# Two-layer graph network on one core: in layer 2, loads by halves of a body, and sums over features as one product and one reduction

**Profiler page.** How to read it: one execution, slowest core, us unless ns; L and a number is a source line. 1 busy time by engine, 2 the same in 40 slices (tenths; PEclk the granted TensorE clock), 3 DMA queues, 4 the chain that set the end, 5 groups by cost and what they waited for, 6 DMA issues and landing times. The chain is left out here.

```text
span 3194.0 us, 64915 instructions
## 1 busy us (share of the span) xinstructions
PE 2111.0 (66%) x13842; PEld 1707.7 (53%) x13842; DVE 2492.8 (78%) x12793; ACT 1622.5 (51%) x3531; POOL 2130.2 (67%) x2223
## 2 busy tenths in 40 slices
PE   1799999999988455555555555555555555555554
PEld 1577777777744455545454445445454444544553
DVE  6777777777736588878888888888788888888887
ACT  2565565565633454544454454545444544454454
POOL 3576766766710277777777777777777777777772
PEclk9999999999999776666766776676667766666666
DMA  8322222222210655555556555555555566556553
GB/s 143 90 71 68 74 69 67 74 68 70 71 56 21 209 167 163 156 168 165 159 158 170 163 159 162 169 163 157 166 164 162 156 170 162 161 158 169 163 159 102
DMA packets 357885, 425.07 MB, mean 133 GB/s; under 512 B 174163, under 2 KB 242141, under 8 KB 357740
## 3 DMA queue, kind: packets, MB, share of 16 engines
q0 software_dynamic: 103728, 266.13, 30.0%
q1 hardware_dynamic: 251800, 156.64, 18.7%
q10 hardware_dynamic: 2212, 0.60, 0.1%
HBM read 399.44 MB, written 23.70 MB: 132 GB/s over the span
## 5 line engine op out<-in xcount | busy, mean ns | idle before, releaser
L1454 POOL DMA_INDIRECT got<-rows,idx x1624 | 1547.6, 953 | 549.3 <-issue 504.2
L1623 PE MATMUL sum_ps<-whot,got 128*128 128x128 f32 x3264 | 677.6, 376 | 654.9 <-DVE whot L1466 586.9
L1623 PEld LDWEIGHTS sum_ps<-whot,got 128*128 128x128 f32 x3264 | 582.5, 268 | 742.8 <-DVE whot L1466 655.4
L1616 PE MATMUL er_ps<-win,hot_t 128*128 128x128 bf16 x4932 | 522.6, 283 | 280.8 <-ACT hot_t L1564 241.8
L768 POOL DMA_INDIRECT got<-x_rows,idx x532 | 539.1, 1013 | 250.5 <-issue 159.8
L1522 DVE CUSTOM_DVE_ANT_0 small_rows<-got,er_ps 128x128 f32<-128x128 f32 x1624 | 369.7, 283 | 379.3 <-DMA got<-rows,idx 352.7
L1616 PEld LDWEIGHTS er_ps<-win,hot_t 128*128 128x128 bf16 x4932 | 463.8, 132 | 322.0 <-ACT hot_t L1564 271.3
L923 ACT CAST work<-c_ps 128x318 bf16<-128x318 f32 x1092 | 455.6, 430 | 338.7 <-PE c_ps L999 326.9
L950 PE MATMUL span_ps<-x_parts,work 128*126 128x393 bf16 x2756 | 609.5, 330 | 0.0
L1466 DVE TENSOR_SCALAR whot<-iota_f,dl,w_s 128x128 f32<-128x128 f32 x1632 | 462.6, 359 | 3.4 <-ACT w_s L1569 3.4
L1597 ACT ACTIVATE small_rows<-er_ps 128x512 f32<-128x512 f32 x406 | 242.3, 597 | 375.6 <-DVE er_ps L1534 374.8
(11 more groups left out here) (240 smaller groups left out, 1845.1 us busy)
## 6 DMA issues: line engine op xcount, KB each, us to landing
work<-dst_row SPq DMA_DIRECT2D x413, 256.0 KB, 3.7
got<-rows,idx POOLq DMA_INDIRECT x1624
win<-parts SPq DMA_DIRECT2D x118, 96.0 KB
got<-x_rows,idx POOLq DMA_INDIRECT x532
idx<-src_rows SPq DMA_DIRECT2D x413, 2.0 KB
parts<-split SPq DMA_DIRECT2D x13, 384.0 KB, 6.8
x_rows<-x_parts SPq DMA_DIRECT2D x2, 2320.5 KB
rows<-nodes SPq DMA_DIRECT2D x13, 256.0 KB, 2.6
```

Source lines behind the costliest of these rows:

```text
L1454: pool.indirect_dma_start(got[:, c, i, :], None, rows, bass.IndirectOffsetOnAxis(ap=idx1[:, c, i:i + 1], axis=0)).then_inc(gathered[c], 16)
L1616: mm = pe.matmul(er_ps[:, c, i * D:(i + 1) * D], hot_t[:, c, i * P:(i + 1) * P], win[:, int(c >= HALF), part, :], start=(part == 0), stop= ...
L1623: mm = pe.matmul(sum_ps[:, 0:P], got[:, c, i, D:2 * D], whot[:, c, i, :], start=(c == 0 and i == 0), stop=(c == NS - 1 and i == STEP - 1))
```

**Starting point.**

| what | value |
|---|---|
| time, median of 3 runs | 3195.15 us (3192.82 to 3195.81) |
| the profiled execution | 3196.11 us, its span 3194.0 us |
| VectorE busy | 2492.8 us (78%) |
| GpSimd busy | 2130.2 us (67%) |
| TensorE busy | 2111.0 us (66%) |
| ScalarE busy | 1622.5 us (51%) |
| first load of `at_now` in the loop, and the last (58 of them, one for each body) | 1116.1 us, 3113.5 us |
| loads of `dst_b` | 413 of 256 KB, 3.7 us from issue to landing (3.1 to 5.9) |
| loads of `idx1` | 413 of 2 KB |
| ScalarE's waits for a load of `dst_b` | 171.4 us in 57 waits |

**Reference program.**

```python
proj = feat @ fc_weight.T
el = proj[src]
er = proj[dst]
e = jnp.sum(jax.nn.leaky_relu(el + er, 0.2) * a, axis=-1)
gate = jax.nn.sigmoid(jnp.sum(el * er, axis=-1))
w = jax.nn.sigmoid(e * gate)
msg = feat[src] * w[:, None]
neigh_sum = jax.ops.segment_sum(msg, dst, num_segments=N)
deg = jax.ops.segment_sum(jnp.ones_like(w), dst, num_segments=N)
neigh = neigh_sum / jnp.maximum(deg, 1.0)[:, None]
rst = (1.0 + eps[0]) * feat + neigh
```

**Modification.** Two things are changed in the loop of layer 2. The targets and the indices of a body are loaded in two pieces (chunks 0 to 2, and chunks 3 to 6) in place of seven, each with one semaphore; for each half SyncE waits for the gathers of its last chunk and reloads its indices, then for the last reading of its targets and reloads these, then for TensorE and reloads its window. And each sum over 128 features, of a chunk of 4 tiles, was four fused instructions that multiply and add up; it is now one product of 128x512 elements, a wait for it, and one `tensor_reduce` to 128x4.

```diff
-            idx_in = [sem(f"idx_in1_{c}") for c in range(NS)]
+            idx_in = [sem(f"idx_in1_{h}") for h in range(2)]
-            dst_in = [sem(f"dst_in1_{c}") for c in range(NS)]
+            dst_in = [sem(f"dst_in1_{h}") for h in range(2)]
+            q_ready = sem("q_ready")
+            e_ready = sem("e_ready")
+            half_of = ((0, HALF), (HALF, NS - HALF))
...
-                    def load_dst(c, col):
-                        sp.dma_start(dst_b[:, c, :],
-                                     dst_row[:, bass.ds(col * P + c * STEP * P, STEP * P)].to_broadcast([P, STEP * P])
-                                     ).then_inc(dst_in[c], 16)
-
-                    def load_idx(c, col):
-                        sp.dma_start(idx1[:, c, :], src_rows[:, bass.ds(col + c * STEP, STEP)]).then_inc(idx_in[c], 16)
+                    def load_dst(h, col):
+                        c, m = half_of[h]
+                        sp.dma_start(dst_b[:, c:c + m, :],
+                                     dst_row[:, bass.ds(col * P + c * STEP * P, m * STEP * P)
+                                             ].to_broadcast([P, m * STEP * P])).then_inc(dst_in[h], 16)
+
+                    def load_idx(h, col):
+                        c, m = half_of[h]
+                        sp.dma_start(idx1[:, c:c + m, :], src_rows[:, bass.ds(col + c * STEP, m * STEP)]
+                                     ).then_inc(idx_in[h], 16)
...
-                        for c in range(NS):
-                            if c in (0, HALF + 1):
-                                sp.wait_ge(er_done, NS * k + (HALF if c == 0 else NS) + 1)
-                                sp.sem_inc(body_begun, 1)
-                                load_window(c > 0, at_next)
+                        for h, c in ((0, HALF - 1), (1, NS - 1)):
+                            sp.wait_ge(gathered[c], 16 * STEP * k + 16 * STEP)
+                            sp.sem_inc(body_begun, 1)
+                            load_idx(h, col_next)
                             sp.wait_ge(apart_done, NS * k + c + 1)
                             sp.sem_inc(body_begun, 1)
-                            load_dst(c, col_next)
-                            sp.wait_ge(gathered[c], 16 * STEP * k + 16 * STEP)
+                            load_dst(h, col_next)
+                            sp.wait_ge(er_done, NS * k + c + 2)
                             sp.sem_inc(body_begun, 1)
-                            load_idx(c, col_next)
+                            load_window(h, at_next)
...
                         for c in range(NS):
-                            pool.wait_ge(idx_in[c], 16 * k + 16)
-                            pool.sem_inc(chunk_begun, 1)
+                            if c in (0, HALF):
+                                pool.wait_ge(idx_in[int(c > 0)], 16 * k + 16)
+                                pool.sem_inc(chunk_begun, 1)
...
                     def score(c, n):
                         dve.wait_ge(l_done, n + 3)
-                        for i in range(STEP):
-                            mm = dve.tensor_tensor_reduce(l_s[:, i, :], l_s[:, i, :], a_all[:], 1.0, 0.0,
-                                                          ALU.mult, ALU.add, e_s[:, c, i:i + 1])
-                        mm.then_inc(e_done, 1)
+                        dve.tensor_tensor(l_s[:], l_s[:], a_all[:].unsqueeze(1).to_broadcast([P, STEP, D]), ALU.mult
+                                          ).then_inc(e_ready, 1)
+                        dve.wait_ge(e_ready, n + 2)
+                        dve.tensor_reduce(e_s[:, c, :], l_s[:], AX.X, ALU.add).then_inc(e_done, 1)
...
-                            for i in range(STEP):
-                                mm = dve.tensor_tensor_reduce(pr_s[:, i, :], el[:, i, :], er[:, i, :], 1.0, 0.0,
-                                                              ALU.mult, ALU.add, q_s[:, c, i:i + 1])
-                            mm.then_inc(q_done, 1)
+                            dve.tensor_tensor(pr_s[:], el, er, ALU.mult).then_inc(q_ready, 1)
+                            dve.wait_ge(q_ready, n + 1)
+                            dve.tensor_reduce(q_s[:, c, :], pr_s[:], AX.X, ALU.add).then_inc(q_done, 1)
...
-                        act.wait_ge(dst_in[c], 16 * k + 16)
+                        act.wait_ge(dst_in[int(c >= HALF)], 16 * k + 16)
```

More of the change, by code:

```diff
@@ L1398, in _ @@
                     load_first(0)
-                    for c in range(NS):
-                        load_idx(c, col)
-                        load_dst(c, col)
+                    for h in range(2):
+                        load_idx(h, col)
+                        load_dst(h, col)
                     def store_parts(h, b):
@@ L1439, in _ @@
                         sp.wait_ge(win_in[h], bodies * 16 + 16)
-                    for c in range(NS):
-                        sp.wait_ge(dst_in[c], bodies * 16 + 16)
-                        sp.wait_ge(idx_in[c], bodies * 16 + 16)
+                    for h in range(2):
+                        sp.wait_ge(dst_in[h], bodies * 16 + 16)
+                        sp.wait_ge(idx_in[h], bodies * 16 + 16)
                     sp.sem_inc(body_begun, 1)
@@ L1580, in _ @@
                     for c in range(TURN):
-                        act.wait_ge(dst_in[c], 16)
+                        act.wait_ge(dst_in[int(c >= HALF)], 16)
                         act.wait_ge(less_done, 1)
```

**Forecast.** GpSimd's gathers bound layer 2 at 35.0 us a body; VectorE, growing to 35.6, was to become the bound. Some 35 us for that and 8 us for later loads made about 3238 us, range 3198 to 3290.

**Outcome.** Change in run time: +1.5%.

The kernel after the change takes 3241.71 us (median of 7, 3235.09 to 3245.69), the kernel before 3195.22 us (8 runs beside it, 3192.09 to 3195.81). The ratio is 1.0147, with a 95% interval of 1.0135 to 1.0158: 47 us slower.

The account below looks back on a forecast made before the run.

Parts of the forecast that it names:

- GpSimd's gathers bound the loop, 35.0 us a body: Layer 2 loop: GpSimd's issue of 28 gathers, 0.95 us each with 0.30 us ahead, takes 35.0 us a body.
- A wide pair takes 1.32 us in place of 0.84: One sum on VectorE: waited-for product 0.72 us plus reduction 0.60 us, 0.48 us more than four fused instructions.
- VectorE's own work is 28.9 us and becomes 35.6, above GpSimd's 35.0: Layer 2 body: two sums in each of seven chunks add 6.7 us, so VectorE becomes the bound.
- The late loads hide, 0.1 to 0.2 us a body: Targets issued later, the second half as one 1 MB load: most hides while gathers run ahead; 8 us in all.
- 35 us for a full VectorE: Layer 2 loop: with VectorE as the bound, 58 bodies grow by some 0.6 us each, 35 us in all.
- 8 us for loads: Layer 2 loop: the later loads of targets by halves add 0.1 to 0.2 us a body, 8 us.
- a way to no change, VectorE staying within 35.0 us: A pair of 1.28 us or less lets VectorE's idle time swallow the increase: 3195 us; within 0.2% given 0.22.

**Why the prediction came close in time and was wrong in its mechanism.**

The main cause of the 47 us: targets are now loaded only behind the last gather of their half, and together with VectorE's longer steps this closes a ring that makes GpSimd, the engine that bounds the loop, wait for TensorE's sum. With the load issued ahead of that wait and nothing else changed, a body of the loop fell from 35.96 to 35.45 us (before the change: 35.21), and the kernel from 1.0147 to 1.0054 of the time before. The other 0.24 us of the 0.75 are gathers that take longer while VectorE works on operands in SBUF: the wide product with `a` and, as far as the traces tell, the weighing of the one-hot matrix.

- **"GpSimd's gathers bound the loop, 35.0 us a body": right.** Measured more closely, 28 gathers with the idle time before them take 35.21 us, and so does a body. A kernel whose VectorE was filled to the same 4.91 us a step, without that product and with targets loaded as before, took 1.0002 (0.9992 to 1.0011) of the time before.
- **"A wide pair takes 1.32 us in place of 0.84": right.** It took 1.31 us: 0.71 us for the product that is waited for, 0.60 for the reduction.
- **"VectorE's own work is 28.9 us and becomes 35.6, above GpSimd's 35.0": wrong, and this was the step that carried the sum.** The 28.9 came from subtracting VectorE's recorded waits (6.1 us a body) from the body. But steps without a wait took 3.98 us at the shortest, seven of them and 0.35 us make 28.2: the recorded waits left out part of the slack. After the change seven steps of 4.93 us make 34.9 us, just under GpSimd's 35.2. That a VectorE this full doesn't bound was shown by the filled kernel above, which lost nothing. The 35 us that the prediction expected from this term were in truth 0.
- **"The late loads hide, 0.1 to 0.2 us a body": wrong in size and in kind.** Alone they cost nothing: with fused sums the kernel took 1.0002 of the time before, though VectorE waited about 7 us a body for what hung on them. With steps of 4.93 us they cost 0.51 us a body, and in a kernel that had only the late loads and a filled VectorE 0.74 (35.95 us). One turn of the ring, read from the rows after the change, takes 34.0 us of gathers, 3.7 to land the last and issue the load, 5.2 to land the targets, 1.8 on ScalarE, 23.6 on VectorE and 3.2 until GpSimd starts again: 71.4 us for two bodies, 35.7 each. With fused sums VectorE's part, some five steps, is about 4.6 us shorter and the turn about 33.4 us a body (an estimate from the steps of 3.98 us), below GpSimd's 35.2, and the ring binds nothing.
- **A term the prediction lacked: the gathers become longer.** GpSimd's busy time grew from 26.68 to 26.93 us a body. With both sums wide and targets loaded as before the body took 35.57 us, and GpSimd's busy time had grown by 0.36 us a body, as much as the body. With only the sum with `a` wide, on a VectorE that waited for gathers for over 3 us a body, the growth was 0.83 us and the kernel took 1.0149 of the time before. A gather that starts 0.05 to 0.54 us into the 128x512 product of `l_s` and `a_all` lasts up to 1.47 us in place of 0.95 and ends 0.8 us after the product. The product of `el` and `er`, with `er` in PSUM, is as wide and as long, and in a kernel with it alone no gather took over 1.07 us. Shorter operations do it too: after the change the time that gathers took beyond 0.946 us each came to 0.26 us a body behind products with `a` (0.19 before) and 0.14 us behind the 128x128 operations that weigh the one-hot matrix (0.02 before). The Trainium skill, SBUF — State Buffer, section "SBUF: two separate sides", says that VectorE with two SBUF inputs and a GpSimd instruction that reads SBUF take turns at a shared port, the later one standing until the first is done. These traces agree for the product with `a`: the gather, which takes its indices from SBUF, ends at a fixed distance from the product's end, not from its own start.

That 3238 us lay so near the measured 3241.71 was luck. Two wrong terms made up for each other: 35 us for a full VectorE that bounds nothing, and 8 us for loads and nothing for the gathers, which together cost 47. The prediction also named a way to no change, VectorE staying within 35.0 us. It did stay within (though not by a cheaper pair, but from a lower start), and the time still grew, because VectorE's slack was also what kept the ring open.

What stays open: why of the gathers that start in the product's first 0.05 us some are lengthened and some aren't (6 of 27 in the kernel with only the sum with `a` wide, 10 of 13 after the change), and what the weighing operations cost by themselves, as no kernel changed them. That a smaller piece than 1 MB would have opened the ring with the old order of waits wasn't tried.

**What to carry to other kernels.**

The work of the fullest engine is only a lower bound for a loop's period: follow the waits through all engines until they come back to the first, count the bodies that one turn spans, and compare turn over bodies with the slowest engine's own work; here moving one load ahead of a wait it didn't need gave back some 30 of 47 us (the ratio fell from 1.0147 to 1.0054). More work on an engine that has slack can still cost time, where that slack was what kept such a ring open. And beside a GpSimd that bounds by issuing gathers, weigh a wide VectorE operation by where its inputs lie: the one with an input in PSUM cost nothing, the one with both in SBUF cost up to 0.83 us a body.

**What the runs showed of the hardware.**

- An indirect gather on GpSimd that started during a 128x512 f32 product of two SBUF tensors ended 0.81 to 0.82 us after the product, in all 153 gathers of one trace that started 0.05 to 0.54 us into it, and in all 48 such gathers of the kernel after the change; undisturbed it takes 0.95 us. It took up to 0.52 us longer. Behind a 128x128 operation of `whot` the distance was the same, 0.81 to 0.83 us, with gathers of up to 1.08 us. I hadn't expected any effect of VectorE on the issue of gathers.
- A `tensor_reduce` of 128x512 f32 to 128x4 took 0.69 us, as long as a product of that size, and the next operation started 0.60 us after it. A product that the next instruction waits for held VectorE for 0.71 us, one without such a wait for 0.60.
- Four fused multiply-and-sum instructions of 128x128 took 0.84 us together, against 1.31 us for a wide product and a reduction, though they are eight instructions in the trace (each with its own reading of the accumulator) against two.
